# First feed-forward product of super tiles 4 to 7 as seven block products, with streamed weight sums and alternating PSUM banks

**Trace summary.** One profiled execution on the slowest core, in us unless ns is written; L12 is line 12 of the kernel. 1 busy time (PEld: TensorE's weight loads), 2 busy tenths in 40 slices (PEclk: granted clock), 3 DMA queues, 4 the chain that ended last, 5 costly groups with the idle time before them and its releaser, 6 DMA issues.

```text
span 1374.1 us, 19882 instructions; the slowest of 8 cores (1360.5 to 1374.1 us)
## 1 busy us (share of the span) xinstructions
PE 1344.7 (98%) x6728; PEld 632.8 (46%) x6728; DVE 694.4 (51%) x1114; ACT 534.0 (39%) x908; POOL 137.8 (10%) x182
## 2 busy tenths in 40 slices
PE   7899999998999999999999999999999999999998
PEld 4444444444444454444444444444444444444444
DVE  2547566564654454076458148148148148238135
ACT  3443333332332345504713713713713713712721
POOL 0000010010100010000122012012012012011002
PEclk9999999999999999999999999999999999999999
DMA  8987877978867466225576446446436436436502
GB/s 221 303 180 145 157 157 158 160 128 148 169 108 143 80 215 197 94 100 198 203 230 204 138 138 215 138 136 216 139 125 217 149 121 217 153 114 199 178 1 108
DMA packets 122162, 219.94 MB, mean 160 GB/s; under 512 B 60624, under 2 KB 62032, under 8 KB 121040
## 3 DMA queue, kind: packets, MB, share of 16 engines
q0 software_dynamic: 34496, 108.01, 31.2%
q1 hardware_dynamic: 87568, 110.66, 28.5%
HBM read 181.03 MB, written 56.62 MB: 173 GB/s over the span
## 4 chain that ended last, share of the span: by engine, by line
PE 94%; DMA 3%; DVE 2%; issue 1%; ACT 0%; SPq 0%; DVEq 0%; ACTq 0%
PE pD L422 32%; PE pD L402 14%; PE pS L479 9%; PE pO L479 9%; PE pD L413 8%; PE pD L431 8%; PE pS L594 4%; PE pO L594 4%; DMA pwT<-pw 2%; PE pD L479 2%; PE pT L479 2%; PE pO L526 1%; PE pS L501 1%; DMA stA<-w_qkv 1%; DMA xs<-x 0%
## 5 line engine op out<-in xcount | busy, mean ns | idle before, releaser
L616 ACT ACTIVATE hrl<-pD 128x512 f32<-128x512 f32 x256 | 152.4, 595 | 355.6 <-PE pD L422 355.5
L422 PE MATMUL pD<-xnc,fcA 128*128 128x512 f16 x1024 | 240.9, 379 | 0.0
L402 PE MATMUL pD<-xnT,wq 128*128 128x512 f16 x1024 | 234.3, 383 | 5.6 <-DVE wq L837 4.2
L422 PE MATMUL pD<-xnc,fcB 128*128 128x512 f16 x1024 | 239.5, 379 | 0.0
L619 ACT ACTIVATE hsb<-hrl 128x512 bf16<-128x512 f32 x256 | 161.2, 630 | 23.8
L422 PEld LDWEIGHTS pD<-xnc,fcB 128*128 128x128 bf16 x1024 | 100.2, 98 | 120.8
L422 PEld LDWEIGHTS pD<-xnc,fcA 128*128 128x128 bf16 x1024 | 100.0, 98 | 119.6
L937 DVE TENSOR_TENSOR hsum<-hsb 128x1024 bf16<-128x1024 bf16 x120 | 77.8, 686 | 151.0 <-ACT hsb L619 127.2
L402 PEld LDWEIGHTS pD<-xnT,wq 128*128 128x128 bf16 x1024 | 98.5, 99 | 116.3 <-issue 11.3
L431 PE MATMUL pD<-wo,oT 128*128 128x512 bf16 x512 | 117.4, 383 | 2.0 <-ACT oT L655 2.0
L413 PE MATMUL pD<-wq,xnT 128*128 128x512 bf16 x528 | 118.9, 379 | 0.0
(11 more groups left out here) (122 smaller groups left out, 1415.0 us busy)
## 6 DMA issues: line engine op xcount, KB each, us to landing
prA<-ws_sc POOLq DMA_DIRECT2D x60, 512.0 KB, 5.9
prB<-ws_sc POOLq DMA_DIRECT2D x60, 512.0 KB, 5.7
xi<-x SPq DMA_DIRECT2D x32, 512.0 KB, 4.1
out<-xi SPq DMA_DIRECT2D x31, 512.0 KB, 5.3
xt<-x SPq DMA_DIRECT2D x24, 512.0 KB, 6.2
ws_sc<-stage SPq DMA_DIRECT2D x20, 512.0 KB, 2.7
xn_sc<-xnT POOLq DMA_DIRECT2D x8, 1024.0 KB, 6.6
st_sc<-stt SPq DMA_DIRECT2D x32, 256.0 KB, 2.3
```

The costliest lines, as they stand in the source:

```text
L402: mm = E.matmul(bank[:], A["wq"][:, base: base + 128], xnT[:, kc, c0: c0 + 512], start=(kc == 0), stop=(kc == 7))
L422: mm = E.matmul(bank[:], A["fcA" if part < 16 else "fcB"][:, w0: w0 + 128], A["xnc"][:, x0: x0 + 512], start=(kc == 0), stop=(kc == 7))
L616: E.activation(dst, pD[n % 3][:], AF.Relu if kind == "fc" else AF.Copy).then_inc(a_d, 1)
```

**Starting point.**

- median of 3 runs: 1374.88 us (1372.13 to 1375.13)
- the profiled execution: 1375.63 us, its span 1374.1 us (slowest core, 7)
- spans of the 8 cores: 1360.5 to 1374.1 us
- granted TensorE clock, per core: 0.994 to 1.000 of full speed
- busy, PE / DVE / ACT / POOL: 98% / 51% / 39% / 10% of the span
- chain that ended last: 94% PE, 3% DMA, 2% DVE
- DMA: 219.94 MB, mean 160 GB/s

**Task.**

```python
xn = layernorm(x)                      # x: (8, 4096, 1024)
s = windowed_attention(xn, w_qkv, w_out, b_out)
h = square(relu(xn @ W_fc.T))          # 1024 -> 4096, "the first product"
y = h @ W_proj.T                       # 4096 -> 1024, "the second product"
spikes = ...                           # 5 steps; equals a count of fixed thresholds that y exceeds
out = x + s * silu(spikes / 5)
```

**Change tried.** For super tiles 4 to 7 the first product is also made as seven block products. The 2048 + 2048 hidden features, 512 + 512 input channels and 256 + 256 tokens are the two halves of each index. A super tile is cut into 8 units of 4 chunks; in a unit each of the seven products is 8 matmuls of 256 columns into one bank, and the banks of a unit alternate between two sets of three. The weight sums of four of the products (m = 2, 5, 7, 6) are made once by DVE in super tile 2, stored in DRAM, and streamed back in every one of these super tiles through a ring of 4 slots of 512 KB that lies over half of `fcB`; one sum (m = 1) is kept in place of part of `fcA`; the weights of m = 3 and 4 are as before. ACT copies M2 to SBUF and makes Relu and Square of three of the four result blocks; DVE folds M5 and M1 in, makes two sums, and makes the fourth block's Relu and Square itself. The ring of the second product has 6 slots in place of 8. The thresholds of the last half of the preceding super tile, the `finish` of its tiles and the token sums of the second product stand between the units on DVE.

```diff
...
+PROJ_SLOTS = 6
+NU = 8
+FC_SLOTS = 4
+
+
+def product_order():
+
+
+    order, ring = [], []
+    for s in range(S0, NS):
+        order += [(s, 0, m) for m in (2, 5, 1)]
+        ring += [("F", s, 0)]
+        for u in range(NU):
+            order += [(s, u, 4), (s, u, 3)]
+            if u + 1 < NU:
+                order += [(s, u + 1, m) for m in (2, 5, 1)]
+                ring += [("F", s, u + 1)]
+            order += [(s, u, 7), (s, u, 6)]
+            ring += [("L", s, u)]
+    return order, ring
...
+def act_pass(s, u, block):
+
+    return 3 * unit(s, u) + {(1, 0): 1, (0, 1): 2, (0, 0): 3}[block]
...
-    pY = (pS[:, 0:512], pS[:, 512:1024], pO[:, 0:512], pO[:, 512:1024])
+    pY = (pO[:, 0:512], pO[:, 512:1024], pS[:, 0:512], pS[:, 512:1024])
     CHAIN = {2: 0, 4: 0, 7: 0, 5: 1, 3: 1, 6: 1, 1: 2}
-    chains = ((pY[0], pY[1], pT[:].bitcast(F32)), (pY[2], pY[3], pD[2][:]))
+    BANKS = ((pS[:, 0:512], pS[:, 512:1024], pT[:].bitcast(F32)), (pD[0][:], pD[1][:], pD[2][:]))
+
+    def unit_bank(s, u, m):
+
+        return BANKS[(s + u) % 2][CHAIN[m]]
+
+    def block_bank(s, g, m):
+
+        home = BANKS[s % 2] if s >= S0 - 1 else BANKS[0]
+        return (home[g], pY[g], BANKS[g][2])[CHAIN[m]]
...
+    slot6, slot7 = w2[:, 8:12, 0:512], w2[:, 12:16, 0:512]
+    fstage, lstage = slot6, slot7
+    half6 = A["prB"][:].bitcast(F16).rearrange("p (f c) -> p f c", f=16)[:, 8:12, :]
+    half7 = A["prB"][:].bitcast(F16).rearrange("p (f c) -> p f c", f=16)[:, 12:16, :]
+    X1, X3, X4 = half6[:, :, 0:256], half6[:, :, 256:512], half7[:, :, 0:256]
+    tk = (A["tk0"][:].rearrange("p (a c) -> p a c", a=4),
+          A["prB"][:].bitcast(F32).rearrange("p (f c) -> p f c", f=16)[:, 12:16, 128:256])
+    xnc3 = A["xnc"][:].rearrange("p (k c) -> p k c", k=8)
+    B11, B12, B21, B22 = (xnc3[:, k0: k0 + 4, c0: c0 + 256] for k0, c0 in ((0, 0), (0, 256), (4, 0), (4, 256)))
+    moving_tokens = {1: X1, 2: B11, 3: X3, 4: X4, 5: B22, 6: B12, 7: B21}
...
+        def product(s, u, m):
+            n = unit(s, u)
+            bank = unit_bank(s, u, m)
+            if m == 2:
+                if u == 0:
+                    E.wait_ge(d_xn, 16 * (s + 1))
+                elif u == 1:
+                    E.wait_ge(v_ac, counted(4 * s - 4, 0))
+                else:
+                    E.wait_ge(a_r, act_pass(s, u - 2, (0, 0)))
+                piece = FC_RING_AT[("F", s, u)]
+                E.wait_ge(d_f[piece % FC_SLOTS], 16 * (piece // FC_SLOTS + 1))
+            elif m == 5:
+                if u == 1:
+                    E.wait_ge(v_ac, counted(4 * s - 2, 0))
+                elif u > 1:
+                    E.wait_ge(v_c, 2 * n - 2)
+            elif m == 1:
+                if s == S0:
+                    E.wait_ge(v_q1, u + 1)
+            elif m == 4:
+                E.wait_ge(a_k, n + 1)
+            elif m == 3:
+                E.wait_ge(v_k, n + 1)
+            elif m == 7:
+                E.wait_ge(a_r, act_pass(s, u, (1, 0)))
+                piece = FC_RING_AT[("L", s, u)]
+                E.wait_ge(d_f[piece % FC_SLOTS], 16 * (piece // FC_SLOTS + 1))
+            else:
+                E.wait_ge(a_r, act_pass(s, u, (0, 1)))
+            if u == 0 and m not in (2, 5):
+                E.wait_ge(v_x, 5 * (s - S0) + {1: 1, 3: 2, 4: 3, 6: 4, 7: 5}[m])
+            if m in (1, 3):
+                held = weight_block("fcA", 4 if m == 1 else 0, u)
+            elif m == 4:
+                held = weight_block("fcB", 4, u)
+            else:
+                slot = fc_slot(FC_RING_AT[("F" if m in (2, 5) else "L", s, u)])
+                held = slot.rearrange("p (k q c) -> p q k c", q=2, k=4)[:, 0 if m in (2, 7) else 1]
+            for b in range(2):
+                for kc in range(4):
+                    mm = E.matmul(bank[:, 256 * b: 256 * b + 256], held[:, kc, 128 * b: 128 * b + 128],
+                                  moving_tokens[m][:, kc, :], start=(b == 0 and kc == 0 and m in (1, 2, 5)),
+                                  stop=(b == 1 and kc == 3), skip_group_check=True)
+            mm.then_inc(p_k, 1)
...
+        def take_unit_m2(s, u):
+            n = unit(s, u)
+            E.wait_ge(p_k, MADE[(s, u, 2)])
+            if n >= 2:
+                E.wait_ge(v_h, n - 1)
+            E.activation(tk[n % 2], four(unit_bank(s, u, 2)), AF.Copy).then_inc(a_k, 1)
+
+        def take_block(s, u, i, j):
+
+            m = {(1, 0): 4, (0, 1): 3, (0, 0): 7}[(i, j)]
+            done = act_pass(s, u, (i, j))
+            hr = A["hrl"][:, 512 * (done % 2): 512 * (done % 2) + 512]
+            if m == 7:
+                E.wait_ge(v_c, 2 * unit(s, u) + 1)
+            else:
+                E.wait_ge(p_k, MADE[(s, u, m)])
+            E.activation(hr, unit_bank(s, u, m), AF.Relu).then_inc(a_r, 1)
+            E.wait_ge(a_r, done)
+            E.activation(h_block(u, i, j), pair(hr), AF.Square).then_inc(a_h, 1)
...
+            if s >= S0:
+                take_unit_m2(s, 0)
+                for u in range(NU):
+                    take_block(s, u, 1, 0)
+                    take_block(s, u, 0, 1)
+                    if u + 1 < NU:
+                        take_unit_m2(s, u + 1)
+                    take_block(s, u, 0, 0)
+                    if 1 <= u <= 4:
+                        gate(TILES[4 * s - 5 + u])
...
+        def fc_weight_sums(u):
+
+            for dst, sem_stored, parts in (
+                    (fstage, d_qf, (("fcB", 0, "fcB", 4, ALU.add), ("fcA", 0, "fcA", 4, ALU.add))),
+                    (lstage, d_ql, (("fcA", 4, "fcB", 4, ALU.subtract), ("fcB", 0, "fcA", 0, ALU.subtract)))):
+                if u > 0:
+                    E.wait_ge(sem_stored, 16 * u)
+                for q, (left, k0, right, k1, how) in enumerate(parts):
+                    E.tensor_tensor(dst[:, :, 256 * q: 256 * q + 256], weight_block(left, k0, u),
+                                    weight_block(right, k1, u), how).then_inc(v_q, 1)
+
+        def kept_sum(u):
+
+            E.wait_ge(p_d, done_with(("fc", S0 - 1, 2 * u + 1)))
+            E.tensor_tensor(weight_block("fcA", 4, u), weight_block("fcA", 0, u), weight_block("fcB", 4, u),
+                            ALU.add).then_inc(v_q1, 1)
+
+        def token_sums(s, parts):
+
+            for k in parts:
+                if k == 0:
+                    E.wait_ge(d_xn, 16 * (s + 1))
+                    if s == S0:
+                        E.wait_ge(d_qf, 16 * NU)
+                        E.wait_ge(d_ql, 16 * NU)
+                    else:
+                        E.wait_ge(p_k, MADE[(s - 1, NU - 1, 6)])
+                if k >= 3:
+                    E.wait_ge(v_x, 5 * (s - S0) + 3)
+                out, left, right, how = ((X1, B11, B22, ALU.add), (X3, B12, B22, ALU.subtract),
+                                         (X4, B21, B11, ALU.subtract), (B12, B11, B12, ALU.add),
+                                         (B21, B21, B22, ALU.add))[k]
+                E.tensor_tensor(out, left, right, how).then_inc(v_x, 1)
+
+        def fold_first(s, u):
+
+            n = unit(s, u)
+            E.wait_ge(a_k, n + 1)
+            E.wait_ge(p_k, MADE[(s, u, 5)])
+            E.tensor_tensor(tk[n % 2], four(unit_bank(s, u, 5)), tk[n % 2], ALU.add).then_inc(v_k, 1)
+
+        def fold_second(s, u):
+
+            n = unit(s, u)
+            E.wait_ge(v_k, n + 1)
+            E.wait_ge(p_k, MADE[(s, u, 1)])
+            own(E.tensor_tensor(tk[n % 2], four(unit_bank(s, u, 1)), tk[n % 2], ALU.subtract))
+            return me[0]
+
+        def combine(s, u, folded):
+
+            n = unit(s, u)
+            E.wait_ge(v_me, folded)
+            E.wait_ge(p_k, MADE[(s, u, 7)])
+            c11, c22 = four(unit_bank(s, u, 7)), four(unit_bank(s, u, 6))
+            E.tensor_tensor(c11, c11, tk[n % 2], ALU.add).then_inc(v_c, 1)
+            E.wait_ge(p_k, MADE[(s, u, 6)])
+            E.tensor_tensor(tk[n % 2], c22, tk[n % 2], ALU.add).then_inc(v_c, 1)
+            E.wait_ge(v_c, 2 * n + 2)
+            z = tk[n % 2].rearrange("p (b a) c -> p b a c", b=2)
+            h = h_block(u, 1, 1).rearrange("p b (a c) -> p b a c", a=2)
+            E.scalar_tensor_tensor(h, z, 0.0, z, ALU.max, ALU.mult).then_inc(v_h, 1)
+
+        def late_half(s, thresholds):
+
+            y = block_bank(s, 1, 6)
+            if 0 in thresholds:
+                last_sum(s, 6, 1)
+            spikes(4 * s + 3, 1, y, thresholds=thresholds)
...
+            elif s < S0:
+                left = TILES[4 * s - 4: 4 * s] if s - 1 in BLOCKED else [4 * s - 1]
+                for k, t in enumerate(left):
                     finish(t)
+                    if s == 2:
+                        fc_weight_sums(2 * k)
+                        fc_weight_sums(2 * k + 1)
...
+            if s == S0 - 1:
+                for u in range(NU):
+                    kept_sum(u)
+            if s >= S0:
+                folded = fold_second(s, 0)
+                for u in range(NU):
+                    now = folded
```

(125 more changed lines are left out.)

81 lines of the change are left out of this document (57 added, 24 removed).

**Predicted.** PE was taken to bound the kernel where the change acts, with DVE and DMA loaded to the brim. 1374.9 - 25.5 (shorter matmul runs) + 10 (waits) + 1 (preparation) = 1360 us, range 1347 to 1377.

**Outcome.** The edit cost 4.8% of the run time.

| | before | after |
|---|---|---|
| device time | 1374.9 us median | 1436.7 to 1443.2 us (four runs) |
| ratio of the two | | 1.048, 95% interval 1.044 to 1.051: slower |
| the profiled execution, its span | 1375.63 us, 1374.1 us | 1440.77 us, 1439.2 us (core 4) |
| DMA moved | 219.9 MB | 262.1 MB |

Some executions fall in a slower state, in which the cores of a die show a lower granted clock; those of the kernel before (1498 us), of the changed kernel (1472 and 1474 us) and of the fifth experiment (1456 us) are left out of all times and ratios here. The change was forecast to save 15 us, and it cost about 65.

What follows compares the result with a forecast made beforehand.

Steps and rivals of the forecast that it cites:

- the shorter run of matmuls: First products of four stages: 448 matmuls of 256 columns at 0.109 us, 48.9 us a stage, gaining 25.5 us in all.
- the waits in the four first products: PE waits in the changed first products, put at 2 to 3 us a stage, 10 us in all.
- the preparation in super tiles 2 and 3: Extra work in super tiles 2 and 3, put at 1 us, as DVE has 30 us idle a stage.
- PE bounds the stage: First product of a super tile: PE is busy in all 55.25 us, DVE for only 20.27 us.
- DVE's passes, 48 us in 49: Changed first product: five more passes per unit, 27.6 us on top of 20.27, before gaps and waits for `sti`.
- 15.7 MB: DMA traffic in a changed first product of 48.9 us, 321 GB/s, with full use put near 320 GB/s.
- PE waits most around units 3 to 6: Changed first products: PE waits most where `finish` stands between DVE's folds, within 2 to 3 us a stage.
- No cost in the second products: Second products: the forecast sum had no term for them.
- The strongest way to be slower: DVE waits for late `sti`, `xi`, ring pieces on saturated DMA: 9 us a stage, 1385 us; slower by over 0.2%: 0.17.
- No cost of a lower clock behind a wait: The forecast sum had no term for a clock drop; PE ran at granted clock 1.00 in the first product before.

Runs made afterwards that it cites:

- the fifth experiment: Changed kernel with the sum ahead of the next unit's folds, four loads behind the last streamed piece, weight sums spread over super tiles 2 and 3: 1387.1 us, ratio 1.010.

**Why the prediction was wrong.**

The prediction was 1360 us (1347 to 1377), and the kernel took 1437 to 1443 us, 4.8% slower than before. The main cause is the order in which the engines and DMA queues take their work, not the amount of it: with three pieces of work moved and none left out, the kernel took 1387.1 us, which takes back 52 of the 65 us. The stages that the change touches grew by 73 us (the profiled core came to the first of them 8 us earlier than the one profiled before). In the terms of the forecast: the shorter run of matmuls brought 25.5 us, as forecast; the waits in the four first products cost 45 us, where 10 were put; the preparation in super tiles 2 and 3 cost 22 us, where 1 was put; and the four second products cost 31 us, where nothing was put.

- **448 matmuls of 256 columns take 48.9 us instead of 55.25, and PE bounds the stage.** The first half was right: eight such matmuls took 0.87 us, 0.109 us each, and with the waits taken away a first product came down to 50.6 us. The second half was not, as the next step shows.
- **PE will wait 2 to 3 us in each first product, for DVE and a full DMA.** This step failed. A first product took 59 to 61 us, 11 us over that floor. The forecast added up DVE's passes, 48 us in 49, and 15.7 MB, and did not ask in which order they come. DVE was busy for only 44.6 us of 60, and the DMA moved 12.8 MB at a share of 0.64. What set the pace was a circle between ACT (57% busy) and DVE (74%). A unit is an eighth of a first product. ACT's copy of one product of the next unit released DVE's folds of that unit; the sum of the present unit stood behind these folds on DVE; ACT's Relu waited for the sum; and ACT's next copy stood behind the Relu. A round took 7.59 us, against PE's 6.1. With that sum moved ahead of the next unit's folds, and nothing else, a unit took 6.12 us and the four first products 224 us instead of 241.
- **PE waits most around units 3 to 6, where the output's multiply and add (`finish`) stands between the folds.** In the changed kernel the circle hid this. It showed once the circle was gone: PE waited up to 2.7 us for a fold that stood behind a `finish`, which itself waited for its input `sti`. Its cost was larger than allowed for. With the three reorderings the four first products took 232 us, and with `finish` left out of them 205 us: 6.8 us each, where 2.5 us was allowed for everything. How much of that is DVE's work and how much the wait for `sti` stays open.
- **1 us for the preparation in super tiles 2 and 3, whose DVE has 30 us to spare.** This step failed: it cost 20.4 us in super tile 2. DVE had the time, but it writes a unit's weight sums over those of the unit before and so waits for their stores, 30.3 us in five waits, ahead of token sums that PE needs. With four units in super tile 2 and four in 3, the 20.4 us were gone.
- **No cost in the second products.** The forecast had no term for them, and gave no reason; this was its largest miss after the first products, 31 us. Four early loads, 2 MB, were issued in the middle of each second product, ahead of pieces of which PE needed the first 7 us after its issue; those then took 12.7 to 13.4 us to land instead of 5.7 to 5.9, and PE stood for 5.8 us. Issuing the four loads last, and nothing else, brought the four second products from 226 to 197 us (before: 194.5).
- **The strongest way to be slower: waits on a saturated DMA, 9 us in each first product, 1385 us.** The waits were of that size, but not for the DMA: in the first products PE waited 0.6 us in all for ring pieces, and DVE about 2 us in each of three of them for `sti`. The DMA was full for 19 us of the second product of super tile 4, at a share of 0.91 to 1.03. Even there fullness was not what held PE: with the four loads issued last the DMA was at 0.92 to 0.99 for 21 us, the pieces landed in 5.9 to 6.0 us, and PE waited for none of them.
- **No cost of a lower clock behind a wait.** This too had no term. Behind the wait of 5.8 us the granted clock was 0.50, which is 1.2 GHz, and nine matmuls came every 0.43 us instead of 0.216; so a second product lost 7.4 us where its wait was 5.8. The Trainium skill, "TensorE: Matmul & The Clock Gate", section "What's actually happening", has 1.2 GHz as the clock of an array that has been idle; by that rule, the trace agrees.

With the three reorderings the kernel is still 1.0% over the kernel before, and by the stages nearly all of that, 11 us, is in the four first products, where `finish` on DVE is what is left of the cost. That the seven products could gain anything in this kernel is not shown by any run: with `finish` left out the kernel took 1378.9 us.

**What to carry to other kernels.**

Before adding up busy times, follow each new semaphore backwards through the program order of both engines: if the path returns to the engine that it began on, one unit later, and that circle is longer than what PE needs for a unit, its length is the pace, even if no engine on it is full. Put an early load behind the loads that are needed sooner, and behind whatever an in-order engine waits for; it does not matter that its slot is free. A small transfer buffer that is written, stored and written again makes a serial chain, whose length is the store's time in its queue and to landing, and not the engine's work.

**What the runs showed of the hardware.**

- Loads of 512 KB took 12.7 and 13.4 us to land when they stood behind four others in the same queue, against 5.7 to 5.9 us before. The DMA was full then (309 GB/s over 19 us), but a full DMA alone did not do it: with the four loads issued behind them, loads of the same size landed in 5.9 to 6.0 us while it moved 310 GB/s over 21 us. What counted was the place in the queue.
- The Trainium skill, "DMA: Bandwidth & Descriptors", section "Where 436 GB/s comes from", puts the HBM side of a core at about 358 GB/s. Over a short stretch the traces went above it: 393 GB/s from 1333 to 1339 us in the changed kernel, at a share of 1.02; over 6 us that figure was no ceiling here. A share near 1 also went with 298 GB/s there (1063 to 1066 us), so no single rate marked a full DMA.
- Matmuls of 256 columns ran at 0.109 us each, half of one of 512 columns (0.216 us), with a weight load of 0.098 us under every one.
